# Biases folded into weights, centred update weights, and layer-norm roots moved between engines in a graph-network kernel

**Trace summary.** The page is one execution under the profiler, slowest core; times in us unless marked ns, Lnnn a source line. Parts: engine busy times, 40 slices in busy tenths (PEclk is TensorE's granted clock), DMA queues, the critical chain, the costliest instruction groups (busy, mean ns, idle before and its releaser), DMA issues. The chain is left out here.

```text
span 2254.6 us, 52224 instructions
## 1 busy us (share of the span) xinstructions
PE 1738.9 (77%) x14594; PEld 1217.3 (54%) x14594; DVE 1694.3 (75%) x6057; ACT 1270.3 (56%) x1818; POOL 1549.9 (69%) x1632
## 2 busy tenths in 40 slices
PE   2568887885788788758688777778778888788796
PEld 1445555555455455534355555556556656556685
DVE  4367888882788789735688888888888888888434
ACT  0158887881888788714354554545545545545334
POOL 3157777773777777756777777777777777777155
PEclk9998998995889899958698998998998888889755
DMA  4210000001010000003444444444444444444101
GB/s 95 60 21 15 14 13 14 14 14 19 13 15 13 14 14 14 14 24 113 126 130 123 126 130 122 127 124 126 130 122 125 127 121 126 123 126 125 29 24 34
DMA packets 145366, 161.41 MB, mean 72 GB/s; under 512 B 74951, under 2 KB 118598, under 8 KB 145222
## 3 DMA queue, kind: packets, MB, share of 16 engines
q0 software_dynamic: 56576, 125.79, 22.0%
q1 hardware_dynamic: 88646, 34.21, 5.9%
HBM read 147.81 MB, written 12.06 MB: 71 GB/s over the span
## 5 line engine op out<-in xcount | busy, mean ns | idle before, releaser
L725 POOL DMA_INDIRECT rows<-tab_x,idx x784 | 774.3, 988 | 266.4 <-issue 232.7
L934 ACT CAST counts<-banks 128x700 bf16<-128x700 f32 x972 | 650.6, 795 | 124.3 <-PE banks L902 117.4
L902 PE MATMUL banks<-comp_hot,lo_hot 128*128 128x350 bf16 x1944 | 477.4, 334 | 118.6 <-DVE comp_hot L943 106.5
L943 DVE TENSOR_SCALAR comp_hot<-wide,comp 128x700 bf16<-128x700 f16 x972 | 393.3, 405 | 9.2 <-issue 9.2
L725 POOL DMA_INDIRECT rows<-tab_p,idx x296 | 303.3, 1025 | 137.9 <-issue 89.0
L1322 PE MATMUL banks<-WQ,eaT 32*128 32x289 f32 x1568 | 232.9, 499 | 212.8 <-DVE s L1412 211.4
L725 POOL DMA_INDIRECT rows<-tab_h,idx x296 | 309.1, 1044 | 95.4 <-issue 88.7
L1412 DVE TENSOR_TENSOR s<-rows,banks 128x578 f32<-128x578 f32 x392 | 279.8, 753 | 120.6 <-DMA rows<-tab_x,idx 93.9
L1426 DVE SCALAR_TENSOR_TENSOR hid<-s,rstd,be1b 128x256 f32<-128x256 f32 x784 | 341.2, 478 | 0.0
L1378 ACT ACTIVATE hid<-hid 128x1024 f32<-128x1024 f32 x196 | 207.2, 1057 | 180.6 <-DVE hid L1426 179.9
L863 PEld LDWEIGHTS bank<-table,counts 128*128 128x128 bf16 x5292 | 256.0, 100 | 95.7 <-ACT counts L934 2.6
(11 more groups left out here) (254 smaller groups left out, 1943.2 us busy)
## 6 DMA issues: line engine op xcount, KB each, us to landing
ebuf<-in_edge_attr SPq DMA_DIRECT2D x98, 128.0 KB
rows<-tab_x,idx POOLq DMA_INDIRECT x784
tab_x<-n_tab SPq DMA_DIRECT2D x12, 578.0 KB, 3.7
rows<-tab_p,idx POOLq DMA_INDIRECT x296
rows<-tab_h,idx POOLq DMA_INDIRECT x296
out<-n_y SPq DMA_DIRECT2D x12, 256.0 KB, 2.3
idx<-in_src SPq DMA_DIRECT2D x172, 4.0 KB
n_xc<-in_x SPq DMA_DIRECT2D x6, 448.0 KB, 3.7
```

The source lines that it names most:

```text
L725: nc.gpsimd.indirect_dma_start(out=rows[u][:, j, :], out_offset=None, in_=table[:, :], in_offset=bass.IndirectOffsetOnAxis(ap=idx[u][:, j: ...
L902: last = nc.tensor.matmul(Z[slot][:, b * 512:b * 512 + HB], lo_hot[oh][:], comp_hot[oh][:, b * HB:(b + 1) * HB], start=True, stop=True)
L934: nc.scalar.copy(to.rearrange("p (b a) w -> p b a w", b=2), of.rearrange("p b (a w) -> p b a w", w=W)).then_inc(f_act, 1)
L943: nc.vector.tensor_scalar(comp_hot[slot][:], wide[:], comp[:, bass.ds(n, 1)], None, ALU.is_equal).then_inc(f_oh, 1)
```

**Starting point.**

| | before |
|---|---|
| median of 3 runs | 2255.47 us (2255.2 to 2255.9) |
| the profiled execution | 2256.36 us, span 2254.6 us |
| busy over the span | TensorE 77%, VectorE 75%, ScalarE 56%, GpSimd 69% |
| x1 stage | 979 to about 1061 us: TensorE granted clock 0.50 until about 1019 us, 1.00 from 1020 us |
| update stage, products | 2121.8 to 2235.4 us, TensorE busy all of it, granted clock 0.50 |
| update stage, after the products | 2235.4 to 2254.6 us |
| chain that ended last | TensorE, lines L1544 to L1548 (the update's products), then GpSimd and ScalarE |

**Task.**

```python
def _layernorm(h, gamma, beta):
    mu = jnp.mean(h, axis=-1, keepdims=True)
    var = jnp.var(h, axis=-1, keepdims=True)
    return (h - mu) * jax.lax.rsqrt(var + EPS) * gamma + beta

x = _layernorm(x + layer0(x))                       # the x1 of the kernel
h = concat([x[row], edge_attr]) @ W1 + b1           # 256 columns an edge
h = gelu(_layernorm(h, g1, be1))
agg = segment_sum(h @ W2 + b2, col)
u = concat([x, agg]) @ Wu + bu                      # the update
u = gelu(_layernorm(u, gu, beu))
x = _layernorm(x + (u + x))                         # the output
```

**Patch.** Setup: the update's weights and bias are centred over their columns; the mean row of each weight and the bias are rearranged so that the x1 that is kept is x1 plus one and the weights carry the biases. The products with rows of ones, and the split of the bias into bf16 parts on GpSimd, go. x1 stage: ScalarE takes the standard deviation (`deviation`), VectorE inverts it one batch later (`invert`), GpSimd only writes x1. Update stage: no mean is subtracted from u; VectorE applies root and gamma from PSUM; one GpSimd power a step serves the first norm of batch m and the second norm of batch m - 2.

```diff
@@ x1_stage
-                            nc.tensor.matmul(to, ones3[:], bias[:, 0:QW], start=True, stop=False)
-                            nc.tensor.matmul(to, x1T[:, t, :], WAX[:], start=False, stop=True).then_inc(s_B, 1)
+                            nc.tensor.matmul(to, x1T[:, t, :], WAX[:], start=True, stop=True).then_inc(s_B, 1)
...
+                    def invert(v, m):
+                        u, n = m % D, len(tiles_in(m))
+                        v.wait_ge(s_std, m + 1)
+                        nc.vector.tensor_tensor(out=offs[u][:, 0:n], in0=ags[u][:, 0:n, 0], in1=stds[u][:, 0:n],
+                                                op=ALU.subtract)
+                        nc.vector.reciprocal(rstds[u][:, 0:n], stds[u][:, 0:n]).then_inc(s_rstd, 1)
...
                             if m < NBT:
                                 front(v, m)
+                            if 0 <= m - 1 < NBT:
+                                invert(v, m - 1)
                             if m >= D:
                                 scale_table(v, m - D)
...
-                            pool.wait_ge(s_var, m + 1)
-                            nc.gpsimd.tensor_scalar(rstds[u][:, 0:n], ags[u][:, 0:n, 1], EPS, None,
-                                                    ALU.add).then_inc(s_rstd, 1)
-                            pool.wait_ge(s_rstd, 2 * m + 1)
-                            nc.gpsimd.tensor_tensor(out=rstds[u][:, 0:n], in0=rstds[u][:, 0:n], in1=halfs[:, 0:n],
-                                                    op=ALU.pow).then_inc(s_rstd, 1)
-                            pool.wait_ge(s_rstd, 2 * m + 2)
+                            pool.wait_ge(s_rstd, m + 1)
                             for k, t in enumerate(tiles_in(m)):
-                                last = nc.gpsimd.tensor_scalar(x1s[:, t, :], us[u][:, k, :], ags[u][:, k, 0:1],
+                                last = nc.gpsimd.tensor_scalar(x1s[:, t, :], us[u][:, k, :], offs[u][:, k:k + 1],
                                                                rstds[u][:, k:k + 1], ALU.subtract, ALU.mult)
...
-                        for m in range(NBT):
-                            keep_turned(m)
-                            if m > 0:
-                                squares(m - 1)
-                        squares(NBT - 1)
+                        def deviation(m):
+                            u, n = m % D, len(tiles_in(m))
+                            act.wait_ge(s_var, m + 1)
+                            nc.scalar.activation(stds[u][:, 0:n], ags[u][:, 0:n, 1], ACT.Sqrt, bias=epsb[:]).then_inc(s_std, 1)
+
+                        for m in range(NBT + 2):
+                            if m < NBT:
+                                deviation(m)
+                            if 0 <= m - 1 < NBT:
+                                keep_turned(m - 1)
+                            if m >= 2:
+                                squares(m - 2)
@@ update_stage
-                                nc.tensor.matmul(to, ones3[:], bias[:, QW:QW + C], start=True, stop=False)
-                                nc.tensor.matmul(to, degrow[:, at], b2Wu[:], start=False, stop=False)
+                                nc.tensor.matmul(to, degrow[:, at], b2Wu[:], start=True, stop=False)
...
                     def by_gamma(v, m):
...
+                        v.wait_ge(s_rs, m + 1)
+                        need(v, s_u2, m - D + 1)
+                        for k in range(len(tiles_in(m))):
+                            last = nc.vector.scalar_tensor_tensor(out=ws[u][:, k, :], in0=banks[m % 4][:, k * C:(k + 1) * C],
+                                                                  scalar=rss[u][:, k:k + 1], in1=gub[:], op0=ALU.mult,
+                                                                  op1=ALU.mult)
+                        last.then_inc(s_w1, 1)
...
                     def _(v):
                         for m in range(NBT + 2):
                             if m < NBT:
                                 first_moments(v, m)
                             if 0 <= m - 1 < NBT:
                                 by_gamma(v, m - 1)
                             if m >= 2:
                                 second_moments(v, m - 2)
+                            v.wait_ge(s_ag, stats[0])
+                            if m >= 2:
+                                nc.vector.tensor_scalar(nms[u][:], ags[u][:, BATCH:, 0], -1.0, None, ALU.mult)
+                            nc.vector.tensor_scalar(ves[u][:, half_of(m)], ags[u][:, half_of(m), 1], EPS, None,
+                                                    ALU.add).then_inc(s_ve, 1)
...
+                            pool.wait_ge(s_ve, m + 1)
+                            need(pool, s_y, m - 2 - D + 1)
+                            power = nc.gpsimd.tensor_tensor(out=rss[u][:, half_of(m)], in0=ves[u][:, half_of(m)],
+                                                            in1=halfs[:, half_of(m)], op=ALU.pow)
...
-                                for k in range(len(tiles_in(m))):
-                                    last = nc.scalar.activation(ws[u][:, k, :], banks[m % 4][:, k * C:(k + 1) * C],
-                                                                ACT.Identity, bias=shs[u][:, k:k + 1],
-                                                                scale=rstds[u][:, k:k + 1])
-                                last.then_inc(s_z, 1)
```

More of the change, by code:

```diff
@@ L132, in gnn @@
         g1x = sb("g1x", [P, QW])
-        bias = sb("bias", [PARTS, QW + C], bf16)
-        ones3 = sb("ones3", [PARTS, P], bf16)
         WQ = sb("WQ", [P, RW])
-        rowA = sb("rowA", [P, QW + C])
         be1b = sb("be1b", [P, H1])
@@ L140, in gnn @@
         epsb = sb("epsb", [P, 1])
-        halfs = sb("halfs", [P, 4])
+        halfs = sb("halfs", [P, 8])
         idx = [sb(f"idx{u}", [P, G], i32) for u in range(2)]
@@ L179, in gnn @@
             b2b = ts_("b2b", [P, C])
-            stat = ts_("stat", [P, 4])
-            tr = ts_("tr", [P, 9, P])
+            W1c, b1c, buc = ts_("W1c", [C, H1]), ts_("b1c", [P, H1]), ts_("buc", [P, C])
+            avg = ts_("avg", [P, P])
+            stat = ts_("stat", [P, 6])
+            tr = ts_("tr", [P, 7, P])
             tr2 = ts_("tr2", [P, HH, EC])
@@ L184, in gnn @@
             s_pool, s_id = sem("s_pool"), sem("s_id")
-            s_v, s_zero = sem("s_v"), sem("s_zero")
+            s_v, s_zero, s_avg, s_fold = sem("s_v"), sem("s_zero"), sem("s_avg"), sem("s_fold")
             s_minmax, s_tmm, s_mm, s_row = sem("s_minmax"), sem("s_tmm"), sem("s_mm"), sem("s_row")
@@ L201, in _ @@
                     sp.dma_start(Wub[:], A["L1_Wu"][C:2 * C, :]).then_inc(s_w, 16)
-                    for to, name in ((g1x[:, 0:H1], "L1_g1"), (rowA[:, 0:H1], "L1_b1"), (b2b[:], "L1_b2")):
+                    sp.dma_start(Wua[:], A["L1_Wu"][0:C, :]).then_inc(s_w, 16)
+                    for to, name in ((g1x[:, 0:H1], "L1_g1"), (b1c[:], "L1_b1"), (b2b[:], "L1_b2"),
+                                     (buc[:], "L1_bu")):
                         sp.dma_start(to, A[name][None, :].broadcast_to((P, to.shape[1]))).then_inc(s_w, 16)
@@ L206, in _ @@
                     sp.dma_start(WR1[:, H0:2 * H0], A["L0_R1"]).then_inc(s_wc, 16)
-                    sp.dma_start(Wua[:], A["L1_Wu"][0:C, :]).then_inc(s_wc, 16)
-                    sp.dma_start(rowA[:, QW:], A["L1_bu"][None, :].broadcast_to((P, C))).then_inc(s_wc, 16)
                     for to, name in ((b1b, "L0_b1"), (be1b, "L1_be1"), (gub, "L1_gu"), (beub, "L1_beu")):
@@ L215, in _ @@
                     sp.dma_start(SWR2[HZ + H0:KZ, :], A["L0_b2"][None, :]).then_inc(s_wc, 16)
-                    sp.wait_ge(s_wc, (8 + PARTS + 2) * 16)
+                    sp.wait_ge(s_wc, (6 + PARTS + 2) * 16)
                 @block.gpsimd
@@ L222, in _ @@
                     nc.gpsimd.memset(ident[:], 0.0)
+                    nc.gpsimd.memset(avg[:], 1.0 / C)
                     nc.gpsimd.memset(S[:], 0.0).then_inc(s_pool, 1)
@@ L279, in _ @@
                                             op=ALU.subtract)
[L281 to L286, removed]
@@ L287, in _ @@
-                    nc.vector.tensor_scalar(W1b[:], W1b[:], stat[:, 1:2], None, ALU.subtract)
-                    link(nc.vector.tensor_scalar(rowA[:, 0:H1], rowA[:, 0:H1], stat[:, 2:3], None, ALU.subtract))
+                    v.wait_ge(s_w, 16 * (4 + P // EC + 4))
+                    centred = (W1a, H1), (W1b, H1), (b1c, H1), (Wub, C), (Wua, C), (buc, C)
+                    for k, (w, n_) in enumerate(centred):
+                        last = nc.vector.tensor_reduce(stat[:, k:k + 1], w[:], AX.X, ALU.add)
@@ new lines, in _ @@
+                    link(last)
+                    nc.vector.tensor_scalar(stat[:, 0:3], stat[:, 0:3], 1.0 / H1, None, ALU.mult)
+                    link(nc.vector.tensor_scalar(stat[:, 3:6], stat[:, 3:6], 1.0 / C, None, ALU.mult))
+                    for k, (w, n_) in enumerate(centred):
+                        to = W1c if k == 0 else w
```

(145 more changed lines are left out.)

**After the run.** The kernel now needs 1.1% more time.

The changed kernel takes 2277.63 us (median of 4 runs, 2272.62 to 2284.33) against 2255.34 us (2254.52 to 2255.9): the ratio is 1.0107, with a 95% interval of 1.0082 to 1.0132. It is slower by about 22 us, and the interval lies clear of 1. The profiled execution is the slowest of the four (2284.33 us, span 2282.4 us), so its difference, 27.8 us of span, is larger than that of the medians.

The account below looks back on a forecast made before the run. The prediction took a serial loop across engines to bound the x1 stage, mostly at half clock, and TensorE's products the update stage before the change. It summed 2255.5 + 31 - 4 = 2282 us, range 2266 to 2294.

Parts of the forecast that it names:

- The loop's step: x1 stage: front, inversion, x1, turn and products run in series, 9.0 us a step at half clock, about 7.6 at full.
- The stage's loss: x1 stage: the last eleven steps come later, mostly at half clock, costing 31 us more.
- its two cases: x1 stage: the last steps end at 1081 us at half clock, or 1066 at full; before, 1050.0.
- The update stage: Update stage: the bias product's removal saves 4 to 14 us, taken as 7; the end costs 3 more; net 4 less.
- The setup: Setup: its few extra operations were put at nothing.
- The rival: x1 and update stages: clock rises without three-row products; x1 costs 16 more, update gives back some 36; 2235 us; faster 0.07.

**Why the prediction was right.**

The main cause of the measured loss is a loop across engines in the x1 stage, which grew by 22.2 of the 27.8 us that the profile grew. VectorE inverts the standard deviation of batch m - 1 only behind the front (residual sum, mean and variance) of batch m, and TensorE issues the product that the front of batch m + 1 needs only behind the turn (the transpose of x1) of batch m - 1. So front, inversion, x1, turn and product run one after the other in every step. Issuing that product ahead of the turn, and nothing else, took the changed kernel from 2277.6 to 2247.3 us (medians of two occasions, on which the kernel before took 2255.3 and 2254.7); putting only the late roots (standard deviation on ScalarE, inversion on VectorE one batch later) into the kernel before took it from 2254.7 to 2287.2 us.

Against the kernel before, the loop loses time where the clock was full. A step of the kernel before took 8.99 us at half clock, no less than the loop's 8.78, but 4.96 us at full clock, against 7.51. And the clock did not stay up: the kernel before kept it at 1.00 from 1020 us on, while in the changed kernel it went up and down, 0.71 on average over the stage.

- **The loop's step**, from front to front, was forecast at 9.0 us at half clock and about 7.6 at full. It measured 8.78 and 7.51 us. The inversion was put at 0.4 us and took 0.2 (from 1002.69 to 1002.91).
- **The stage's loss** was forecast at 31 us (last front from 1050 to 1081 us, or 1066 at full clock). The last front came at 1074.4 us and the stage grew by 22.2 us, 23.1 in a second profile. This is the term that was mis-sized, and it lies between its two cases: the eleven last steps took 8.35 us on average (982.6 to 1074.4 us), not 9.0, as the step at half clock was 8.78 us and some had the turn and products partly or wholly at full clock.
- **The update stage** was forecast to give back 7 us for the bias product that went and to lose 3 behind its end. The product gave back 0.03 us a tile, 1.5 us in all: a tile went from 2.33 to 2.30 us, and the 0.22 us of idle weight load before the bias product moved to the one-row degree product that comes next. The end behind the products grew from 19.1 to 20.0 us. Last gather to end: 1.3 us less, not 4.
- **The setup** was put at nothing. Its last operation on the weights started 2.7 us later (29.43 to 32.15 us). The first front of the x1 stage came 1.0 us later in the profile, but it lies between 977.8 and 979.2 us in two profiles with the old setup and between 979.0 and 984.9 in four with the new, so how much of the 2.7 us reaches it stays open.
- **The edge pass** was not in the sum. It took 5.9 us more in the profile, but 1025.5 to 1027.4 us in two profiles with the old x1 arithmetic and 1027.8 to 1033.7 us in four with the new. Its code is the same. The length goes with the granted clock of TensorE in it, 0.88 in the shortest (1025.5 us), 0.86 in the changed kernel's first profile and 0.85 in the longest; why the clock differs stays open, and run-to-run scatter (2242.6 to 2264.7 us for the kernel before on one chip) isn't excluded.
- **The rival**, a clock that rises in both stages once the three-row bias products are gone, did not come: over the x1 stage the mean granted clock was 0.71 (before 0.74), and the update stage stayed at 0.50 from about 2152 us to its end. What kept it there goes with the degree product, one row a tile: with that left out too, the clock rose about 5 us into the stage and the time behind the last gather fell by 49.7 us. The 36 us that the prediction gave a risen clock in the update stage were worked out from no row.

The medians differ by 22 us, where 27 were forecast (31 in the x1 stage less 4 in the update stage). The mechanism was right; that the total came so near is in part luck, as the loss was put 9 us too high and the gain 3 us too high, and the setup and the edge pass stood at nothing.

**What to carry to other kernels.**

When work is put one pipeline step later on one engine, follow the ring through all engines' instruction orders: an engine that issues "turn this batch, then products for a later one" turns a harmless delay into a loop of everything in series. The sum of the ring's durations gave the step to within 0.3 us, though every engine had idle time. Compare it with the step of the busiest engine at each clock: here the loop's 8.78 us at half clock were no more than the 8.99 that TensorE had needed before, and its 7.51 us at full clock were 2.5 more than the 4.96 before. And where such a loop closes, look first at the order of instructions on the engine that has a ready product queued behind a waiting one; here two exchanged lines were worth 30 us.

**What the runs showed that was not expected.**

In the update stage the product over one row cost more than one over 128 rows. Leaving out the two instructions of the degree product shortened a tile from 2.30 to 1.28 us at half clock, so they cost 1.02 us; in the kernel without them, two instructions of a full 128-row product take 0.43 us from start to start.

The clock was the larger surprise. With the degree product TensorE was busy without a gap for about 110 us, nearly all of it at a granted clock of 0.50; without it, in the one run of that kernel, the clock was 1.00 some 5 us into the stage, and the time from the last gather to the end fell from 158.0 to 108.3 us. The Trainium skill (TensorE: Matmul & The Clock Gate, Part 1) has it that sustained activity of TensorE releases the throttle; the trace without the degree product agrees, and the one with it, where TensorE's records leave no gap and the clock is 0.50, does not. Whether the single row itself or the gaps around it hold the clock down was not told apart.
